# Row maxima of two attentions: the causal mask added in a fused VectorE operation for each head, keys and queries projected once, and new orders on four engines

## The chip, the cores and the metric

The kernel runs on one core of a Trainium2 chip. The metric is the device time of that core in microseconds (us), the median of the runs; lower is better.

## The reference, cut to what matters

Two layers, each an attention and a feed-forward part, run on x of shape (16, 512, 128), so 16 batches of 512 tokens of 128 channels. The feed-forward part of layer 0 has an attention of its own, so the kernel has three attentions.

- Layer 0, attention ("dense" below): 16 heads of 64 channels. `scores = k q^T` for each head, the entries above the diagonal replaced by -1e10, divided by 8, softmax over the last axis, then v and an output projection of 1024 to 128 channels.
- Layer 0, feed-forward ("block" below): a layer norm, a depthwise causal convolution of width 3, and an attention of 16 heads of 8 channels. Its keys and queries are turned: `q * cos + rotate_half(q) * sin`, where `rotate_half` swaps the halves of a head's 8 channels and negates one. Scores above the diagonal are -1e30. Then a layer norm, a router that picks one of 4 experts for each token, and that expert's gated network of 512 inner channels.
- Layer 1, attention ("L1" below): a flash attention over blocks of 64 keys with a running maximum and a sum of its own for each block.
- Layer 1, feed-forward: three linear maps of 352 inner channels with activations and weights rounded to 4 bits in blocks of 16.

What the change touches in it:

```
# layer 0, attention
scores = einsum('bach,baCh->bacC', k, q)
masked = tril(scores) - 1e10 * (1 - mask);  attn = softmax(masked / sqrt(64))
# layer 0, feed-forward, its attention
q = q * cos + rotate_half(q) * sin;  k = k * cos + rotate_half(k) * sin
scores = where(causal, q k^T / sqrt(8), -1e30);  p = softmax(scores)
```

## The kernel before, in words

**Streams.** One step of the kernel handles one batch of 512 tokens in each of five streams, which are at different batches: *early* (two batches ahead: first layer norm, convolution, projection of the block's keys and queries), *ahead* (one ahead: the block's attention), *dense* and *after* (the batch itself: dense attention, experts, norms between), and *behind* (one back: all of layer 1). `pipeline` runs 19 such steps, the first and last ones with only some of the streams.

**Orders.** Each compute engine walks a list that is written out by hand, `ORDERS["pe"]` (TensorE), `"dve"` (VectorE), `"act"` (ScalarE), `"pool"` (GpSimd), lines 141 to 243. An entry such as `("scores", 3, 1)` calls the engine's part of that step, which first waits on semaphores that the other engines' parts raise. Nothing overtakes within an engine, so the place in the list decides what stands behind a wait. SyncE (SP) issues loads and stores in an order of its own, which the change leaves as it is.

**Dense scores.** A unit `("scores", p, t)` is a pair p of two heads and a query tile t of 128 rows; it has 128 (t+1) key columns for each head, so 8 pairs x 4 tiles = 32 units a batch. TensorE computes both heads into two banks of PSUM (L1584) and then adds the mask of the diagonal tile by one matmul for each head of an identity and an upper-triangular constant (`ident_b`, `up_b`, L1587). VectorE takes the negated maximum of both heads in one reduction (L1210) into `nma`. ScalarE waits for it (L872), takes the exponent of each head with that bias and sums it in the same instruction (L877). Two pairs of banks take turns for the scores and for `("kq", p)`, so the next unit but one waits for ScalarE. `("v", p)` and `("z", p)` are the values and the product with them, `("ao")` the output projection (L1656).

**Block scores, first pass.** `("row_max", u)`: 44 units a batch, since units of narrow tiles hold up to four heads in one bank (for four heads: 1 unit of tile 0, 2 of tile 1, 4 of tile 2, 4 of tile 3, so 11). TensorE computes scores from the stacked keys and queries `kst`, `qst` (L1702) and adds the same mask by a matmul for each head (L1704), into banks 5 and 6 in turn; VectorE reduces a unit in one operation (L1275) into `nmx`. When all are done, `("shift_rows")` turns the negated maxima with TensorE, VectorE splits them in three bf16 parts, and three DMAs of SP put them into three extra rows of `qst`. The second pass, `("exps", u)`, computes the scores transposed, with the shift in the same matmul (L1721) and its own mask matmul (L1723, left as it is), ScalarE takes the exponent, and `("attend", g, j)` multiplies with the values.

**Block keys and queries.** `("project", z, k)`, z = 0, 1 for the two of them: TensorE multiplies `hc` by `wrot[2z]` for k = 0 and by `wrot[2z+1]`, the same weight with its halves of channels swapped, for k = 1, both times into bank 4 (L1680). VectorE multiplies the one by the cosine and the other by the sine table and adds (L1252, L1255). `("split", z)` splits the result in bf16 parts, and SP loads them into `qst` and `kst` as the stacked rows, 18 DMAs a batch (L671).

**Around it.** `("block_max1")` and `("running_max1")` are the maxima of the L1 attention on VectorE; its scores come from `("scores1", 0..7)` on TensorE and ScalarE. After them GpSimd subtracts the running maximum in four operations (`("shift1", 0..3)`, L739), VectorE computes the differences `dm` of the running maxima (its own `("shift1", 3)`, L1396), ScalarE takes exponents and VectorE sums them (`("sum1", 0..3)`). `("project1")` is the L1 output projection (L1852), behind the sum over heads `("mix1", 1)` and VectorE's evacuation of it (L1424). `("values1")` evacuates the L1 values with their bias (L1371).

Of the kernel before, what the change touches and what calls it, by code (L numbers as in the profile page):

```python
# [14 lines left out]
P = 128  # L15
# [45 lines left out]
def shape_constants():  # L61
# [14 lines left out]
    k[:, K_SIN:K_SIN + T] = np.repeat(np.sin(ang) * sign, HEADS, 0)  # L76
# [9 lines left out]
    carried=1, xnTd_ready=1, avp_psum=8, av_ready=8, kq_psum=8, kq_ready=8, as_psum=32, amax=32, aexp_done=64,  # L86
# [6 lines left out]
    x_loaded=16, xn_ready=4, xh_ready=4, xhT_psum=1, h_ready=1, conv_ready=1, qk_psum=4, rope_read=4,  # L93
# [42 lines left out]
for _p in range(PAIRS):  # L136
# [6 lines left out]
        ("kq", 0), ("divide", 0), ("v", 0), ("divide", 1), ("kq", 1), ("divide", 2), ("scores", 0, 0), ("v",  # L143
        1), ("scores", 0, 1), ("divide", 3), ("scores", 0, 2), ("join",), ("scores", 0, 3), ("project_y",),
        ("kq", 2), ("scores", 1, 0), ("scores", 1, 1), ("scores", 1, 2), ("z", 0), ("project_v",),
        ("transpose3",), ("v", 2), ("scores", 1, 3), ("route",), ("kq", 3), ("scores", 2, 0), ("rank",),
        ("scores", 2, 1), ("scores", 2, 2), ("z", 1), ("v", 3), ("scores", 2, 3), ("kq", 4), ("transpose2",),
        ("keys1",), ("row_max", 0), ("row_max", 1), ("queries1",), ("values1",), ("scores", 3, 0), ("row_max",
        2), ("scores1", 0), ("row_max", 3), ("row_max", 4), ("scores1", 1), ("row_max", 5), ("row_max", 6),
        ("scores1", 2), ("row_max", 7), ("row_max", 8), ("scores1", 3), ("row_max", 9), ("row_max", 10),  # L150
        ("scores1", 4), ("scores1", 5), ("scores", 3, 1), ("scores1", 6), ("row_max", 11), ("row_max", 12),
        ("scores1", 7), ("scores", 3, 2), ("row_max", 13), ("z", 2), ("row_max", 14), ("row_max", 15),
        ("row_max", 16), ("v", 4), ("scores", 3, 3), ("kq", 5), ("row_max", 17), ("row_max", 18), ("row_max",
        19), ("scores", 4, 0), ("row_max", 20), ("scores", 4, 1), ("scores", 4, 2), ("row_max", 21), ("z", 3),
# [127 lines left out]
def build_layers(nc, w, x, consts, out, h_sorted, y_sorted):  # L282
    B = x.shape[0]
    with ExitStack() as ctx:
        def sb(name, shape, dt=F32):
            return ctx.enter_context(nc.sbuf_tensor(name, shape, dt))
# [286 lines left out]

        block = ctx.enter_context(nc.Block())

        PREP_DVE = 42
        PREP_PE = 15
        PREP_ACT = 11

# [1350 lines left out]
```

## Time and profile before

| | |
|---|---|
| runs shown | 3 |
| median | 3572.19 us (3565.97 to 3573.68) |
| span of the profiled execution | 3561.9 us, 53255 instructions |
| time of the profiled execution around its span | not given |
| mean granted TensorE clock over the span | 0.942 of 2.4 GHz |
| `qst<-share_h` (the shift rows' DMA) from issue to landing | 2.2 us, 48 issues |

A profile is one execution, recorded instruction by instruction. PE is TensorE, DVE VectorE, ACT ScalarE, POOL GpSimd, SPq the DMA issues of SyncE; L1584 is line 1584 of the kernel before. The busy shares of a span are means over stretches with different limits, so they are read together with windows of one batch, of which 16 follow one another in the steady part. Matmuls are pipelined: their records overlap, and the start of one to the start of the next is what it takes of the engine.

### The profile page before, as it was taken

Reading aid. Unit: us, or ns where it says so; the run is one execution under the profiler, and the core shown is the slowest. Engines: PE = TensorE matmul, PEld = TensorE weight load, DVE = VectorE, ACT = ScalarE, POOL = GpSimd, SP = SyncE. Lnnn points to the kernel's source line nnn. Section 1 sums busy time; section 2 is a strip of 40 time slices with the busy share of each in tenths; the row PEclk is TensorE's granted clock in tenths of the full one; section 3 lists DMA queues with packets and bytes.
Section 4 is the critical chain, followed back from the end, with each engine's and each line's share of the span. In section 5 each row is a group of like instructions: output and inputs, shape, how many; then the busy total and the mean of one; then the engine's idle time right before and its main releaser. Section 6 shows DMA issues by size and latency. Waiting matters only on the chain.

```text
span 3561.9 us, 53255 instructions
## 1 busy us (share of the span) xinstructions
PE 3055.1 (86%) x19535; PEld 1694.9 (48%) x19535; DVE 2179.6 (61%) x4810; ACT 1777.2 (50%) x4252; POOL 858.2 (24%) x1140
## 2 busy tenths in 40 slices
PE   2689799898989989898988989898898989898764
PEld 1245455454545545454554545454554645454432
DVE  5554665756666675667667666766667576654442
ACT  0255555465545546555555655555554555555421
POOL 0010222313222131322223132312213231221323
PEclk7699999999999999999999999999999999999965
DMA  4130302021020302002030300103030120200000
GB/s 105 20 45 1 53 2 44 13 31 26 8 49 2 45 13 37 19 11 46 2 46 11 42 15 18 39 2 55 2 44 12 21 36 2 52 2 12 9 12 3
DMA packets 112900, 89.39 MB, mean 25 GB/s; under 512 B 11202, under 2 KB 107268, under 8 KB 112644
## 3 DMA queue, kind: packets, MB, share of 16 engines
q1 hardware_dynamic: 93956, 70.25, 12.6%
q0 software_dynamic: 4096, 8.40, 0.9%
q10 hardware_dynamic: 14592, 7.34, 0.7%
q8 instruction: 159, 2.61, 0.3%
q14 instruction: 97, 0.79, 0.1%
HBM read 27.05 MB, written 16.19 MB: 12 GB/s over the span
## 4 chain that ended last, share of the span: by engine, by line
PE 67%; DVE 16%; ACT 6%; POOL 4%; issue 3%; DMA 2%; SPq 2%; ACTq 0%; POOLq 0%; DVEq 0%
PE ps L1584 8%; PE ps L1601 7%; PE ps L1742 5%; PE ps L1721 4%; PE ps L1822 4%; DVE nma L1210 4%; PE ps L1561 3%; PE ps L1656 3%; PE ps L1574 3%; PE ps L1645 3%; PE ps L1632 3%; PE ps L1623 3%; PE ps L1702 3%; PE ps L1587 2%; DVE dm L1396 2%
## 5 line engine op out<-in xcount | busy, mean ns | idle before, releaser
L877 ACT ACTIVATE share_a<-ps,nma 128x128 f32<-128x128 f32 (+3 forms) x1024 | 530.7, 525 | 493.8 <-DVE nma L1210 457.8
L1210 DVE TENSOR_REDUCE nma<-ps 128x2 f32<-128x256 f32 (+3 forms) x512 | 420.3, 824 | 376.1 <-PE ps L1587 374.0
L945 ACT ACTIVATE share_z<-ps 128x512 f32<-128x512 f32 (+1 forms) x704 | 372.4, 559 | 355.6 <-PE ps L1723 223.0
L1275 DVE TENSOR_REDUCE nmx<-ps 128x1 f32<-128x384 f32 (+3 forms) x704 | 426.6, 634 | 182.5 <-PE ps L1704 180.6
L722 POOL TENSOR_TENSOR vn<-va,rla 128x512 f32<-128x512 f32 x128 | 133.5, 1043 | 1395.9 <-DVE rla L1181 1395.9
L1702 PE MATMUL ps<-kst,qst 96*128 96x128 bf16 (+3 forms) x1024 | 275.3, 319 | 116.0 <-DVE nmx L1275 77.5
L1601 PE MATMUL ps<-share_a,vn 128*64 128x512 f32 (+3 forms) x2048 | 318.2, 454 | 23.5 <-POOL vn L722 22.4
L1721 PE MATMUL ps<-qst,kst 99*128 99x512 bf16 (+3 forms) x1024 | 257.7, 305 | 41.7 <-DMA qst<-share_h 23.7
L798 POOL TENSOR_TENSOR share_s<-share_s 128x352 f32<-128x352 f32 (+1 forms) x80 | 80.4, 1006 | 830.1 <-DVE share_s L1084 830.1
L1584 PE MATMUL ps<-kq_odd 64*128 64x128 f32 (+3 forms) x1024 | 215.2, 497 | 50.0 <-ACT share_a L877 48.1
L1561 PE MATMUL ps<-xnTd,wkqT 128*128 128x512 f32 x512 | 251.0, 613 | 0.0
L1584 PE MATMUL ps<-share_g 64*128 64x128 f32 (+3 forms) x1024 | 229.1, 527 | 10.0 <-ACT share_a L877 4.7
L1601 PEld LDWEIGHTS ps<-share_a,vn 128*64 128x64 f32 x2048 | 140.1, 141 | 199.6 <-issue 132.0
L1704 PE MATMUL ps<-up_b,ident_b 128*128 128x128 bf16 x1024 | 206.6, 229 | 0.0
L1721 PEld LDWEIGHTS ps<-qst,kst 99*128 99x128 bf16 x1024 | 99.5, 98 | 222.2 <-ACT share_z L945 99.4
L1702 PEld LDWEIGHTS ps<-kst,qst 96*128 96x128 bf16 x1024 | 102.2, 100 | 213.5 <-DVE nmx L1275 142.1
L877 ACT ACTIVATION_READ_ACCUMULATOR share_a<-ps,nma 128x1 f32 x1024 | 203.8, 199 | 0.0
L1742 PE MATMUL ps<-share_z,vones 128*32 128x512 f32 (+3 forms) x2048 | 188.8, 445 | 11.0 <-ACT xnTd L921 7.7
L1723 PE MATMUL ps<-low_b,ident_b 128*128 128x128 bf16 x1024 | 195.3, 221 | 0.0
L1587 PEld LDWEIGHTS ps<-up_b,ident_b 128*128 128x128 bf16 x1024 | 59.0, 98 | 244.9 <-issue 230.8
L1822 PE MATMUL ps<-share_q,share_s 128*128 128x512 f32 x256 | 151.0, 673 | 28.4 <-ACT share_s L982 24.6
L1574 PE MATMUL ps<-wvT,xnTd 128*128 128x128 f32 x1024 | 144.1, 284 | 36.5 <-ACT share_z L882 35.4
(250 smaller groups left out, 5812.2 us busy)
## 6 DMA issues: line engine op xcount, KB each, us to landing
qst<-part SPq DMA_DIRECT2D x144, 128.0 KB
kst<-part SPq DMA_DIRECT2D x144, 128.0 KB
share_r<-h_sorted SPq DMA_DIRECT2D x16, 448.0 KB, 3.5
y_sorted<-share_a ACTq DMA_DIRECT2D x16, 448.0 KB, 3.0
xin<-in_L_attn_x SPq DMA_DIRECT2D x16, 256.0 KB, 3.9
xk<-xn SPq DMA_DIRECT2D x16, 256.0 KB, 16.1
xres<-in_L_attn_x SPq DMA_DIRECT2D x16, 256.0 KB, 13.5
out<-xn SPq DMA_DIRECT2D x16, 256.0 KB, 17.1
```

What stands on the lines that cost most here:

```text
L877: activation(pa[:, h % 4, OFF[t]:OFF[t] + P * (t + 1)], ps[:, b + k, 0:P * (t + 1)], ACT.Exp, bias=nma[:, h, t:t + 1], accum_out=la[:, h, ...
L945: activation(pt[:, n % 2, h % 4:h % 4 + k, 0:wd], src, ACT.Exp, scale=SCALE_B)\
L1210: v.tensor_reduce(nma[:, 2 * p:2 * p + 2, t], ps[:, b:b + 2, 0:P * (t + 1)], AX.X, ALU.max, negate=True).then_inc(amax, 1)
L1275: v.tensor_reduce(nmx[:, h:h + k, t], src, AX.X, ALU.max, negate=True).then_inc(bmax_ready, 1)
L1561: ins = mm(ps[:, b + z, :], wkqT[:, z, 2 * DA * p:2 * DA * (p + 1)], xnTd[:, :], start=True, stop=True)
L1574: ins = mm(ps[:, 4, tile(t)], xnTd[:, tile(t)], wvT[:, 2 * DA * p:2 * DA * (p + 1)], start=True, stop=True)
L1584: mm(ps[:, b + k, 0:P * (t + 1)], kq[p % 2][rows, 0, tile(t)], kq[p % 2][rows, 1, 0:P * (t + 1)], start=True, stop=False)
L1601: ins = mm(ps[DA * k:DA * k + DA, 4, 0:P * (t + 1)], vn[:, h % 4, t, :], pa[:, h % 4, OFF[t]:OFF[t] + P * (t + 1)], start=(t == NT - 1), s ...
L1702: mm(ps[:, b, o:o + wd], qst[0:SHIFT_ROW, h, tile(t)], kst[0:SHIFT_ROW, h, 0:wd], start=True, stop=False)
L1721: mm(ps[:, b, o:o + wd], kst[0:SHIFT_ROW + PARTS, h, tile(j)], qst[0:SHIFT_ROW + PARTS, h, j * P:T], start=True, stop=False)
L1742: ins = mm(ps[32 * k:32 * k + 32, 4, j * P:T], vones[:, c0:c0 + 32], pt[:, n % 2, k, 0:T - j * P], start=(j == 0), stop=(j == NT - 1))
L1822: mm(ps[:, 7, :], qbd[:, 2 * p:2 * p + 2, :].rearrange("c h q -> c (h q)"), k1T, start=True, stop=False)
```

## The change

For a masked row maximum VectorE gets one operation for each head and tile, `masked_min`: it reads the scores from PSUM, negates them (`scale=-1.0`), adds a causal table `causal_b` (its last 128 columns the mask, the others zero), writes the sum back over the scores in PSUM, and gives the minimum over the row as the accumulator. That minimum is the negated row maximum, as before. The mask matmuls of both first passes (L1587, L1704) go. A dense unit has two such operations instead of one reduction (64 a batch instead of 32); a `row_max` unit has one for each of its heads (64 a batch instead of 44). ScalarE reads the negated, masked scores with `scale=-1.0`, and waits for the minimum of each head by itself instead of for both.

Keys and queries of the block are projected once (`wqk`); `rotate_half` is done by VectorE, which multiplies each half of the partitions of the projection by the sine table of the other half (the table is stored rolled by 64 rows).

All four orders are rewritten. The diff, with the orders cut to the places named in this text (z, project1, shift_rows, ao and exps at the end of the dense scores; running_max1, shift1 and sum1; split):

```diff
-    carried=1, xnTd_ready=1, ..., as_psum=32, amax=32, aexp_done=64,
+    carried=1, xnTd_ready=1, ..., as_psum=32, amax=64, aexp_done=64,
-    x_loaded=16, ..., conv_ready=1, qk_psum=4, rope_read=4,
+    x_loaded=16, ..., conv_ready=1, qk_psum=2, rope_read=6,
-    k[:, K_SIN:K_SIN + T] = np.repeat(np.sin(ang) * sign, HEADS, 0)
+    k[:, K_SIN:K_SIN + T] = np.roll(np.repeat(np.sin(ang) * sign, HEADS, 0), P // 2, 0)
 ORDERS pe:
-        ... ("row_max", 41), ("row_max", 42), ("z", 6), ("scores", 7, 3), ("row_max", 43), ("mix1", 1), ("project1",),
-        ("shift_rows",), ("z", 7), ("sort",), ("exps", 0), ("exps", 1), ("ao",), ("gate", 0), ("value", 0), ...
+        ... ("scores", 7, 3), ("row_max", 40), ("z", 6), ("mix1", 1), ("row_max", 41), ("row_max", 42), ("z", 7), ("project1",),
+        ("row_max", 43), ("sort",), ("shift_rows",), ("ao",), ("exps", 0), ("exps", 1), ("gate", 0), ("exps", 2), ...
 ORDERS dve:
-        ... ("block_max1", 1), ("running_max1",), ("scores", 3, 2), ("row_max", 13), ("row_max", 14), ("row_max", 15),
-        ("row_max", 16), ("shift1", 3), ("sum1", 0), ("sum1", 1), ("scores", 3, 3), ("sum1", 2), ("sum1", 3), ("row_max", 17), ...
+        ... ("scores", 3, 2), ("block_max1", 1), ("running_max1",), ("row_max", 14), ("shift1", 3), ("sum1", 0),
+        ("sum1", 1), ("sum1", 2), ("sum1", 3), ("row_max", 15), ("row_max", 16), ("scores", 3, 3), ("row_max", 17), ...
-        ... ("gate", 5), ("value", 5), ("project", 1, 1), ("split", 1), ("up1", 2), ..., ("round_h", 3, 2), ("down1",),
+        ... ("project", 1), ..., ("up1", 2), ..., ("round_h", 3, 2), ("split", 1), ("down1",),
 ORDERS pool:
-        ... ("norm", 2), ("scatter",), ("shift1", 0), ...
+        ... ("scatter",), ("norm", 2), ("shift1", 0), ...
 VectorE:
+            def masked_min(t, at, dst):
+                return v.tensor_tensor_reduce(out=at, in0=at, in1=causal_b[:, T - P * (t + 1):T], scale=-1.0,
+                                              scalar=3e38, op0=ALU.add, op1=ALU.min, accum_out=dst)
                 def scores(p, t):
-                    v.tensor_reduce(nma[:, 2 * p:2 * p + 2, t], ps[:, b:b + 2, 0:P * (t + 1)],
-                                    AX.X, ALU.max, negate=True).then_inc(amax, 1)
+                    for k in range(2):
+                        masked_min(t, ps[:, b + k, 0:P * (t + 1)], nma[:, 2 * p + k, t:t + 1]).then_inc(amax, 1)
                 def row_max(u):
-                    src = ps[:, 5 + u % 2, 0:k * wd].rearrange("p (k w) -> p k w", w=wd)
-                    v.tensor_reduce(nmx[:, h:h + k, t], src, AX.X, ALU.max, negate=True).then_inc(bmax_ready, 1)
+                    for n in range(k):
+                        ins = masked_min(t, ps[:, 5 + u % 2, n * wd:(n + 1) * wd], nmx[:, h + n, t:t + 1])
+                    ins.then_inc(bmax_ready, 1)
-                def project(z, k):
+                def project(z):
-                    v.tensor_tensor(rope[:, k, :], ps[:, 4, :], (cosT, sinT)[k], ALU.mult).then_inc(rope_read, 1)
-                    if k:
-                        dve.wait_ge(rope_read, count(nn, EARLY["rope_read"], 2 * z + 2))
-                        link_e(v.tensor_tensor(rope[:, 0, :], rope[:, 0, :], rope[:, 1, :], ALU.add))
+                    v.tensor_tensor(rope[:, 0, :], ps[:, 4, :], cosT, ALU.mult).then_inc(rope_read, 1)
+                    v.tensor_tensor(rope[low, 1, :], ps[high, 4, :], sinT[high, :], ALU.mult).then_inc(rope_read, 1)
+                    v.tensor_tensor(rope[high, 1, :], ps[low, 4, :], sinT[low, :], ALU.mult).then_inc(rope_read, 1)
+                    dve.wait_ge(rope_read, count(nn, EARLY["rope_read"], 3 * z + 3))
+                    link_e(v.tensor_tensor(rope[:, 0, :], rope[:, 0, :], rope[:, 1, :], ALU.add))
 ScalarE, scores:
-                    act.wait_ge(amax, count(i, DENSE["amax"], 4 * p + t + 1))
+                        act.wait_ge(amax, count(i, DENSE["amax"], 8 * p + 2 * t + k + 1))
-                                   bias=nma[:, h, t:t + 1], accum_out=la[:, h, t:t + 1]).then_inc(aexp_done, 1)
+                                   bias=nma[:, h, t:t + 1], scale=-1.0, accum_out=la[:, h, t:t + 1]).then_inc(aexp_done, 1)
 TensorE, scores (row_max alike):
-                        mm(ps[:, b + k, 0:P * (t + 1)], kq[p % 2][rows, 0, tile(t)], kq[p % 2][rows, 1, 0:P * (t + 1)],
-                           start=True, stop=False)
-                    for k in range(2):
-                        ins = mm(ps[:, b + k, tile(t)], ident_b[:, :], up_b[:, :], start=False, stop=True)
+                        ins = mm(ps[:, b + k, 0:P * (t + 1)], kq[p % 2][rows, 0, tile(t)],
+                                 kq[p % 2][rows, 1, 0:P * (t + 1)], start=True, stop=True)
 TensorE, project:
-                    mm(ps[:, 4, :], wrot[:, 2 * z + k, :, :].rearrange("c d h -> c (d h)"), hc[:, :],
+                    mm(ps[:, 4, :], wqk[:, z, :, :].rearrange("c d h -> c (d h)"), hc[:, :],
```

## Rows read from the trace of the kernel before

**Rows 1.** The page: busy time of each engine, share of the span, instructions.
```profile
PE 3055.1 (86%) x19535; PEld 1694.9 (48%) x19535; DVE 2179.6 (61%) x4810; ACT 1777.2 (50%) x4252; POOL 858.2 (24%) x1140
```

**Rows 2.** The page: the chain of waits that ended last, by engine.
```profile
PE 67%; DVE 16%; ACT 6%; POOL 4%; issue 3%; DMA 2%; SPq 2%; ACTq 0%; POOLq 0%; DVEq 0%
```

**Rows 3.** Windows of one batch: us; busy PE, PEld, DVE, ACT, POOL; PEclk, DMA, GB/s.
```profile
1602.00:1644.00 42.00, 37.05 (x222) 20.55 (x218) 27.34 (x98) 24.08 (x64) 2.08 (x2) 1.00 0.56 74
1644.00:1662.00 18.00, 16.27 (x91) 8.20 (x90) 11.76 (x18) 5.50 (x10) 3.26 (x4) 1.00 0.00 1
1662.00:1681.00 19.00, 12.02 (x60) 5.36 (x60) 18.02 (x22) 11.11 (x25) 11.96 (x12) 0.91 0.17 53
1681.00:1733.00 52.00, 49.74 (x339) 25.85 (x339) 32.96 (x60) 27.98 (x81) 18.07 (x35) 0.97 0.00 1
1733.00:1806.60 73.60, 70.44 (x521) 44.12 (x518) 45.08 (x104) 42.19 (x87) 18.24 (x20) 1.00 0.06 14
```

**Rows 4.** Waits of PE, whole kernel: us in total, times, longest us.
```profile
PE ps L1584 <- ACT share_a L877: 52.8, 67, 3.2
...
PE ps L1852 <- DVE share_q L1424: 24.2, 16, 1.6
PE ps L1721 <- DMA qst<-share_h: 23.7, 12, 3.8
```

**Rows 5.** Timeline of PE: start us, us, engine, line, operation, count.
```profile
1610.10 0.28 PE L1587 MATMUL ps<-up_b,ident_b 128*128 128x128 bf16 x2
1610.22 0.61 PE L1754 MATMUL ps<-ident,share_r 128*128 128x128 f32 x4
...
1644.55 0.22 PE L1704 MATMUL ps<-up_b,ident_b 128*128 128x128 bf16 x1
1644.61 0.22 PE L1702 MATMUL ps<-kst,qst 96*128 96x128 bf16 x1
...
1760.61 1.07 PE L1680 MATMUL ps<-hc,wrot 128*128 128x512 f32 x2
1761.52 1.02 PE L1623 MATMUL ps<-wgv,share_a 128*128 x2
```

**Rows 6.** Groups of DVE by line and form: busy us, mean ns | idle before, releaser.
```profile
L1275 DVE TENSOR_REDUCE nmx<-ps 128x1 f32<-128x512 f32 x256 | 169.7, 679 | 22.7 <-PE ps L1704 21.2
L1275 DVE TENSOR_REDUCE nmx<-ps 128x1 f32<-128x384 f32 x256 | 133.1, 550 | 30.8 <-PE ps L1704 30.4
...
L1252 DVE TENSOR_TENSOR kq_odd<-ps,tab 128x512 f32<-128x512 f32 x64 | 44.1, 690 | 41.8 <-PE ps L1680 41.2
```

**Rows 7.** Timelines of DVE and ACT: two reductions; an exponent's accumulator read.
```profile
1686.52 1.28 DVE L1275 TENSOR_REDUCE nmx<-ps 128x1 f32<-128x512 f32 x2
...
1609.41 0.19 ACT L877 ACTIVATION_READ_ACCUMULATOR share_a<-ps,nma 128x1 f32 x1
1609.51 0.36 ACT L877 ACTIVATE share_a<-ps,nma 128x128 f32<-128x128 f32 x1
```

**Rows 8.** Timelines of POOL and DVE: the L1 subtractions and `dm`; an earlier overlap.
```profile
1666.72 7.47 POOL L739 TENSOR_TENSOR share_s<-share_s,rm 128x1024 f32<-128x1024 f32 x4
...
1669.33 4.94 DVE L1396 TENSOR_TENSOR dm<-rm 128x56 f32<-128x56 f32 x1
...
1646.30 1.90 POOL L730 TENSOR_TENSOR share_s<-q1T,tab 128x1024 f32<-128x1024 f32 x1 [12.06 <-ACT q1T L978]
...
1647.47 0.69 DVE L1371 TENSOR_TENSOR share_q<-ps,b1bc 128x512 f32<-128x512 f32 x1 [1.02 <-PE ps L1813]
```

**Rows 9.** Timeline of PE: the output projection.
```profile
1736.83 7.36 PE L1656 MATMUL ps<-woT,share_z 128*128 128x128 f32 x64
```

**Rows 10.** SP's queue; a window (columns as rows 3); PE: the stacked keys' load.
```profile
1802.68 6.10 SPq L671 DMA_DIRECT2D qst<-part  x9
...
1844.00:1846.00 2.00, 1.51 (x4) 0.38 (x2) 2.00 (x5) 0.89 (x3) 0.00 (x0) 1.00 0.24 75
...
1848.45 0.22 PE L1702 MATMUL ps<-kst,qst 96*128 96x128 bf16 x1
```

More of the change, by code:

```diff
@@ L148 @@
[L148 to L152, printed above, removed]
@@ new lines @@
+        ("row_max", 36), ("row_max", 37), ("v", 7), ("probs_T1", 1, 2), ("scores", 7, 0), ("scores", 7, 1),
+        ("row_max", 38), ("probs_T1", 1, 3), ("row_max", 39), ("scores", 7, 2), ("scores", 7, 3), ("row_max",
+        40), ("z", 6), ("mix1", 1), ("row_max", 41), ("row_max", 42), ("z", 7), ("project1",), ("row_max",
+        43), ("sort",), ("shift_rows",), ("ao",), ("exps", 0), ("exps", 1), ("gate", 0), ("exps", 2), ("exps",
+        3), ("value", 0), ("exps", 4), ("transpose_xq",), ("gate", 1), ("exps", 5), ("exps", 6), ("value", 1),
@@ L204 @@
[L204 to L208 removed]
+        ("divide", 0), ("divide", 1), ("scores", 0, 0), ("divide", 2), ("scores", 0, 1), ("divide", 3),
@@ new lines @@
+        ("take_over",), ("scores", 0, 2), ("scores", 0, 3), ("project_y",), ("begin",), ("ln3_stats",),
+        ("norm", 0), ("scores", 1, 0), ("ln3_root",), ("scores", 1, 1), ("scores", 1, 2), ("ln3_apply",),
+        ("scores", 1, 3), ("ln2_stats",), ("norm", 1), ("scores", 2, 0), ("route",), ("scores", 2, 1),
+        ("scores", 2, 2), ("place",), ("scores", 2, 3), ("ln2_root",), ("ln2_apply",), ("scores", 3, 0),
+        ("row_max", 0), ("row_max", 1), ("values1",), ("row_max", 2), ("row_max", 3), ("row_max", 4),
@@ new lines @@
+        36), ("row_max", 37), ("scores", 7, 0), ("scores", 7, 1), ("row_max", 38), ("norm", 6), ("scores", 7,
+        2), ("scores", 7, 3), ("row_max", 39), ("norm", 7), ("row_max", 40), ("row_max", 41), ("mix1", 1),
+        ("project1",), ("row_max", 42), ("row_max", 43), ("round_x", 0), ("shift_rows",), ("round_x", 1),
+        ("round_x", 2), ("ln0_stats",), ("ln0_root",), ("add_ao",), ("ln0_apply",), ("gate", 0),
+        ("ln1_apply",), ("value", 0), ("conv",), ("gate", 1), ("value", 1), ("gate", 2), ("up1", 0), ("value",
@@ L209 @@
+        2), ("round_h", 0, 0), ("project", 0), ("split", 0), ("gate", 3), ("round_h", 0, 1), ("value", 3),
+        ("round_h", 0, 2), ("gate", 4), ("value", 4), ("up1", 1), ("round_h", 1, 0), ("project", 1),
+        ("round_h", 1, 1), ("round_h", 1, 2), ("gate", 5), ("value", 5), ("up1", 2), ("gate", 6), ("value",
+        6), ("round_h", 2, 0), ("round_h", 2, 1), ("round_h", 2, 2), ("up1", 3), ("round_h", 3, 0),
+        ("round_h", 3, 1), ("round_h", 3, 2), ("split", 1), ("down1",),
     ],
```

179 lines of the change are left out of this document (79 added, 100 removed), and 18 rows, old and new, of the table act.

## The prediction

> **What bounds the kernel now.** I read five views in this order. The page's busy shares: TensorE is busy 86% of the span, VectorE 61%, ScalarE 50% [rows 1]. The chain that ended last lies 67% on TensorE and 16% on VectorE [rows 2], so the sum has to be made on TensorE, except in stretches where VectorE ends last. So I cut one steady batch, the 204.6 us from its first keys at 1602 to those of the next, into its stages [rows 3]. There the reader sees three kinds. At 1681-1733 and 1733-1806.6 TensorE is the bound (49.7 of 52 us, 70.4 of 73.6) and VectorE has room (33.0 and 45.1). At 1662-1681 VectorE is the bound: 18.0 of 19 us, while TensorE has 12.0 and its granted clock falls to 0.91. At 1602-1644 and 1644-1662 both wait for one another: TensorE 37.1 of 42 and 16.3 of 18, VectorE 27.3 and 11.8. Last, the list of TensorE's waits gives what single waits cost over the whole kernel [rows 4].
>
> **Masks off TensorE.** The ends of matmuls in the trace overlap, so I go from start to start. The two mask matmuls of one score unit take 1610.22 - 1610.10 = 0.12 us, one mask matmul of a row maximum takes 1644.61 - 1644.55 = 0.06 us [rows 5]. A batch has 8 pairs x 4 tiles = 32 score units (3.84 us) and 64 head tiles of row maxima (3.84 us). **Projection.** A 128x512 fp32 matmul stands as two records and takes 1761.52 - 1760.61 = 0.91 us [rows 5]; four a batch become two, 1.82 us. Together 9.5 us a batch, 152 us in 16 batches, 4.3% of the span: the most that TensorE can give back by itself.
>
> **The fused operation on VectorE.** The trace has none, so I build it from the nearest rows. A reduction of 512 columns takes 679 ns and one of 384 takes 550: 1.01 ns a column [rows 6]. Two of 512 back to back take 1.28 us, the second one 0.68, so the first holds the engine 0.60 us: 0.08 us beside its columns [rows 7]. A sum of one PSUM and one SBUF operand of 512 columns, which writes to SBUF, takes the same 690 ns [rows 6], so I price the streaming of the new operation like the old reduction. What no row shows is that it writes back into the PSUM it reads: below, that can save nothing (the columns still pass once); above, I take twice the streaming (a rival below). The running minimum also has to be written out. The nearest rows are ScalarE's: its accumulator read stands in the trace as an instruction of its own, 0.19 us long, and the next one starts 0.10 us after it [rows 7]. I take 0.10 us for each new operation, with 0 (no such instruction) and 0.19 as ends.
> By the Trainium skill, "VectorE: DVE Perf Modes", section "Two Vector instructions with no wait between them", an operation that also writes out its accumulator is two instructions; nothing in this trace shows one on VectorE, and by it the sum stands as I make it.
> Scores go from 32 two-head reductions to 64 operations: 32 x 0.08 + 64 x 0.10 = 9.0 us a batch. Row maxima go from 44 to 64: 20 x 0.08 + 64 x 0.10 = 8.0. The rotary step has four operations for each of z = 0, 1 instead of three; a half-partition one of 512 columns priced like the whole one [rows 6], back to back, is 2 x 0.6 = 1.2 us. VectorE thus gains 18 us on 135. Where that falls decides.
>
> **Stage by stage, us a batch.**
> 1602-1644: 12 score units lose 12 x 0.12 = 1.4 on TensorE. VectorE's added 24 x 0.10 + 12 x 0.08 = 3.4 lies in its 14.7 idle. -1.4.
> 1644-1681: row maxima 0 to 16 (27 head tiles, 17 units) and the 4 units of pair 3. VectorE gets 14 more operations and 35 accumulator reads: 14 x 0.08 + 35 x 0.10 = 4.6. Units 0 to 10 (5 x 0.08 + 16 x 0.10 = 2.0) lie in the 6.2 us that it idles before 1662; if that cover were gone they would cost 2.0. The other 2.6 are on the path, and TensorE's masks there give nothing back. +2.6.
> The same stretch, new order: the subtraction `dm` now follows the running maximum with one row maximum between, instead of three to four and a score maximum. GpSimd's four subtractions run 1666.72-1674.19 and `dm`, issued at 1669.33, ends at 1674.27, with the last of them [rows 8]. Issued about 2.3 us earlier it blocks VectorE's queue 2.3 us longer; behind it stand four sums, then row maxima 15 and 16, on which TensorE's next units wait. The operations that used to fill these 2.3 us still have to run. +2.3.
> By the Trainium skill, "SBUF — State Buffer", section "Who interferes with whom", an operation with two SBUF inputs contends with GpSimd, and the first to issue holds the port for its whole instruction; that would be a wait of one subtraction. The row differs, the wait lasted to the fourth, and I go by the row; by the page alone the +2.3 would be nothing.
> The new operation itself has one SBUF operand: the sum at 1647.47 ran 0.69 us inside a GpSimd instruction (1646.30-1648.20) [rows 8], so I price no block for it.
> 1681-1733: TensorE loses 16 x 0.12 + 37 x 0.06 = 4.1. VectorE gets 26 x 0.08 + 69 x 0.10 = 9.0, so 42.0 of the some 46.4 us that are left: covered, barely. -4.1. TensorE's wait for the sum over heads before `project1`, 24.2 us in 16 [rows 4], now has row maxima 41, 42 and the last z ahead of it. -1.5.
> 1733-1806.6: projections, -1.8, with the rotary's 1.2 in VectorE's 28 idle. TensorE's wait for the shift rows' DMA, 23.7 us [rows 4], now has the output projection (7.4 us [rows 9]) in front of it instead of behind the first two exponent units; from the transpose VectorE needs one rounding step and four short ones and the DMA 2.2 us (the table of the profile), which fits. -1.5.
> Sum: -1.4 + 2.6 + 2.3 - 4.1 - 1.5 - 1.8 - 1.5 = -5.4 us, x 16 = -86 us.
> At nothing I price: ScalarE's scale of -1 and its second wait in a unit (the first head's exponent may start one operation earlier, and the second operation, 0.70 us at 512 columns, is about as long as that exponent; behind it queue evacuations that TensorE awaits, and nothing of them is later); TensorE's wait of projection 1 for three rotary reads, long past by then; the split of z = 1 at VectorE's end, since the load it feeds can't be issued before the last exponent unit anyway [rows 10]; the shorter set-up (three instructions less, ends from 2 us less to 2 more).
> The profiled span is 3561.9 us and the page gives no time around it; the median of the runs, 3572.2, lies 10.3 above. 3572.2 - 86 = **3486 us**.
>
> **Rivals.**
> A, slower: writing into PSUM halves the new operation. 40,960 columns a batch x 1.01 ns = 41 us on VectorE. At 1681-1733 that is 23 us on 42.0 where 46.4 are left, +19; in the stretch before +6; some 25 us a batch, +400: 3890. For it: no operation of VectorE in this trace writes PSUM. Against: nothing shows such a limit either. It decides early: with x us more for an operation, 19 of them lie on the path before 1681 and 69 after, with 4.4 us of room: 19x + 69x - 4.4 = 5.4, x = 0.11. From 0.81 us for 512 columns, start to start, against my 0.70, the kernel is slower. At the accumulator's upper end (0.09 more) it is 19 x 0.09 + (69 x 0.09 - 4.4) = 3.5 us a batch, 3542.
> B, no change: the VectorE stretch is longer than priced. 0.91 in 19 us is some 3.4 us at the 1.2 GHz level after TensorE stood idle [rows 3]. If it idles twice as long there, another 3.4 us at half pace (1.7) and some 3.5 us of row maxima that now come after the sums instead of before take the 5.4 back: 3572. Against: TensorE has other units to run.
> C, capped: row maximum 0 needs the stacked keys. Their load is issued from 1802.68, the DMA engines fall quiet by 1846, the first row maximum starts at 1848.45 [rows 10]: 2.4 us of room. If the first stage speeds up more than that, it waits there; at worst its 1.4 us are lost: 3508.
> D, more: no accumulator instruction (19 x 0.10 = 1.9 a batch) and `dm` no longer than before (2.3): 3486 - 67 = 3419; the waits of scores for ScalarE, 52.8 us in all [rows 4], could shrink too, since the first head's exponent starts earlier: to 3405.
>
> **How the numbers follow.** Forecast 0.45, A 0.16, B 0.12, C 0.12, D 0.15. The range reaches from D's end, 3405, past the accumulator's upper end (3542) to 3600, where A's mild part is in; A's rest and a little below 3405 stay out. 0.2% (7 us) is what the three runs, 3566 to 3574, can tell. Faster: forecast, C, D and a quarter of B, 0.75. Same: 0.05 of B. Slower: A and the rest of B, 0.20.
>
> **What would show it.** Steps right: TensorE's start-to-start sum 9.5 us a batch smaller, no mask matmuls but those of the exponents; 2048 fused operations, 0.69 us at 512 columns, each followed by about 0.10; `dm` near 7 us and ending with the fourth GpSimd subtraction; the waits before `project1` and for the shift rows gone; the last stage some 3 us shorter. Wrong: fused operations well over 0.8 us; VectorE near full at 1681-1733; a wait for the stacked keys each batch; TensorE's clock lower for longer after the sums.

## The result, and the profile after

The changed kernel takes 3378.1 us (median of 4 runs, 3370.9 to 3390.1) against 3572.9 us before: ratio 0.9462, 95% interval 0.9432 to 0.9492. It is faster, as forecast, but by 195 us where 86 were forecast, and it lies below the range (3405 to 3600). The profiled execution has a span of 3378.3 us; before, 3561.9.

The page of the changed kernel, busy time of each engine (as [rows 1]) and the chain that ended last (as [rows 2]):

```profile
PE 2893.4 (86%) x17423; PEld 1612.7 (48%) x17423; DVE 2296.7 (68%) x7719; ACT 1738.4 (51%) x4252; POOL 870.8 (26%) x1140
...
PE 56%; DVE 13%; issue 8%; POOL 8%; DMA 7%; ACT 4%; SPq 4%; POOLq 0%; DVEq 0%; ACTq 0%
```

TensorE lost 2112 instructions (2048 masks, 64 records of 32 projections) and 162 us of busy time; VectorE gained 117 us in all: `dm` takes 53 us less (76.8 to 23.7), everything else 170 more, 11 a batch where 18 were forecast. TensorE's share of the chain fell from 67% to 56%, and "issue", time in which an engine waits for nothing that the profile shows, rose from 3% to 8%.

One batch in windows (columns as [rows 3]): first keys to first row maximum, to the end of the L1 scores, to the end of the four sums, to `project1`, to the next keys:

```profile
1702.20:1742.90 40.70, 35.31 (x203) 19.59 (x199) 28.80 (x138) 22.63 (x62) 2.23 (x3) 1.00 0.58 77
1742.90:1761.10 18.20, 15.18 (x69) 6.78 (x67) 15.06 (x59) 7.21 (x15) 7.01 (x7) 1.00 0.18 55
1761.10:1775.30 14.20, 6.97 (x32) 3.54 (x31) 10.45 (x15) 7.36 (x15) 7.69 (x5) 0.73 0.00 1
1775.30:1822.00 46.70, 46.32 (x266) 22.91 (x268) 35.65 (x152) 30.10 (x87) 18.51 (x37) 0.94 0.00 1
1822.00:1896.70 74.70, 70.86 (x527) 45.94 (x523) 52.50 (x119) 40.56 (x86) 19.09 (x20) 0.98 0.05 12
```

The third is the one to read: the stretch of the sums was 19 us and is 14.2. VectorE, which bound it before with 18.02 us of work, has 10.45 there and now idles too. Of the difference `dm` gives 3.3 us; most of the rest is row and score maxima that the new order puts outside the stretch.

TensorE's waits in the changed kernel (as [rows 4]):

```profile
PE ps L1589 <- ACT share_a L876: 89.7, 38, 5.7
...
PE ps L1711 <- issue: 41.6, 15, 2.9
...
PE ps L1723 <- DMA qst<-share_h: 3.8, 1, 3.8
```

The wait before `project1` (24.2 us in 16) has all but gone, and so has nearly all of that for the shift rows' DMA (23.7). In their place stand 2.9 us a batch before the turn of the shift rows (L1711), and the waits of scores for ScalarE grew from 52.8 to 89.7.

VectorE, the fused operations back to back (timeline):

```profile
1775.82 0.73 DVE L1028 CUSTOM_DVE_ANT_0 ps<-ps,causal_b 128x512 f32<-128x512 f32 x1
1776.47 0.14 DVE L1028 DVE_READ_ACCUMULATOR2_ANT nma<- 128x1 f32 x1
1776.47 0.73 DVE L1028 CUSTOM_DVE_ANT_0 ps<-ps,causal_b 128x512 f32<-128x512 f32 x1
```

From start to start 0.65 us at 512 columns, where 0.70 was forecast and 0.60 is the old reduction [rows 7]: writing back into PSUM and the accumulator's read, an instruction of its own, together add 0.05 us.

Stages of a steady batch, us, means over 11 batches, worked out from the starts of TensorE's matmuls: A first keys to first row maximum, B to the end of the last L1 score, C to the first matmul of the output projection or of an exponent unit (whichever is first), D to the next keys. The shift rows' wait lies in C, so the forecast's -1.5 for it is counted there. The kernels below the line are those of the next section.

| kernel | A | B | C | D | sum |
|---|---|---|---|---|---|
| before | 42.7 | 17.8 | 74.8 | 70.3 | 205.6 |
| changed | 41.3 | 18.5 | 66.9 | 68.5 | 195.2 |
| forecast of the difference | -1.4 | B and C together -2.2 | | -1.8 | -5.4 |
| measured difference | -1.4 | +0.7 | -7.9 | -1.8 | -10.4 |
| --- | | | | | |
| e4, before with scatter first | 42.8 | 17.8 | 70.9 | 70.5 | 202.0 |
| e5, new operations, scatter first | 43.6 | 17.8 | 72.9 | 70.3 | 204.5 |
| e10, old row maxima, new orders | 41.5 | 18.7 | 70.5 | 68.0 | 198.7 |
| e7, changed with zero masks | 41.5 | 18.7 | 71.0 | 68.3 | 199.5 |
| e9, changed, GpSimd busy | 42.2 | 18.2 | 69.5 | 68.1 | 198.0 |
| e12, loads late | 41.6 | 18.6 | 64.2 | 67.7 | 192.1 |
| e13, sums interleaved | 41.7 | 18.3 | 64.8 | 68.2 | 193.0 |

So the step that missed lies in C. Thirteen steady steps at -10.4 are 135 of the 184 us of the spans' difference; the other 49 are in the three steps that fill the pipeline and the three that drain it, 18 of them from the first keys to the second (178.1 us before, 159.7 now).

### The profile page after: what moved, and what is told of

The parts are those of the page before. It is cut to its first block, busy times and chain, and to the rows that moved or that the text cites. A ratio compares the mean times of both kernels' runs of the same rounds, so it can differ in the third digit from the quotient of the medians.

```text
span 3378.3 us, 51928 instructions
## 1 busy us (share of the span) xinstructions
PE 2893.4 (86%) x17423; PEld 1612.7 (48%) x17423; DVE 2296.7 (68%) x7719; ACT 1738.4 (51%) x4252; POOL 870.8 (26%) x1140
## 4 chain that ended last, share of the span: by engine, by line
PE 56%; DVE 13%; issue 8%; POOL 8%; DMA 7%; ACT 4%; SPq 4%; POOLq 0%; DVEq 0%; ACTq 0%
PE ps L1589 6%; PE ps L1824 5%; PE ps L1604 5%; PE ps L1659 4%; DMA yg<-y_sorted,place_i 4%; PE ps L1566 4%; DVE ps L1028 4%; PE ps L1723 4%; PE ps L1744 4%; POOL share_s L738 4%; PE ps L1705 3%; PE ps L1626 3%; PE ps L1635 3%; SPq L670 3%; PE ps L1648 3%
## 5 line engine op out<-in xcount | busy, mean ns | idle before, releaser
L1028 DVE CUSTOM_DVE_ANT_0 ps<-ps,causal_b 128x384 f32<-128x384 f32 (+3 forms) x2048 | 949.9, 519 | 256.7 <-PE ps L1705 172.3
L1705 PE MATMUL ps<-kst,qst 96*128 96x128 bf16 (+3 forms) x1024 | 252.0, 329 | 86.0 <-DMA kst<-part 44.1
L1566 PE MATMUL ps<-xnTd,wkqT 128*128 128x512 f32 x512 | 284.3, 683 | 29.7 <-ACT share_a L876 29.7
L1705 PEld LDWEIGHTS ps<-kst,qst 96*128 96x128 bf16 x1024 | 85.9, 101 | 263.9 <-issue 138.4
L1589 PE MATMUL ps<-share_g 64*128 64x128 f32 (+3 forms) x1024 | 206.0, 488 | 2.6 <-ACT share_a L876 0.7
L1744 PE MATMUL ps<-share_z,vones 128*32 128x512 f32 (+3 forms) x2048 | 172.7, 442 | 1.4 <-ACT share_z L944 0.8
L1589 PEld LDWEIGHTS ps<-kq_odd 64*128 64x128 f32 x1024 | 81.3, 194 | 188.9 <-ACT share_a L876 119.2
L981 ACT COPY share_s<-ps 128x512 f32<-128x512 f32 x128 | 75.0, 586 | 184.0 <-PE ps L1826 184.0
L738 POOL TENSOR_TENSOR share_s<-share_s,rm 128x1024 f32<-128x1024 f32 x64 | 119.7, 1901 | 175.8 <-DVE rm L1391 175.8
L1566 PEld LDWEIGHTS ps<-xnTd,wkqT 128*128 128x128 f32 x512 | 99.8, 213 | 113.9 <-issue 79.2
```

The costliest lines, as they stand in the source:

```text
L738: nc.gpsimd.tensor_tensor(two, two, peak.unsqueeze(2).to_broadcast([P, 2 * NFB, FLASH]), ALU.subtract).then_inc(sub1_ready, 1)
L1028: return v.tensor_tensor_reduce(out=at, in0=at, in1=causal_b[:, T - P * (t + 1):T], scale=-1.0, scalar=3e38, op0=ALU.add, op1=ALU.min, acc ...
L1566: ins = mm(ps[:, b + z, :], wkqT[:, z, 2 * DA * p:2 * DA * (p + 1)], xnTd[:, :], start=True, stop=True)
L1589: ins = mm(ps[:, b + k, 0:P * (t + 1)], kq[p % 2][rows, 0, tile(t)], kq[p % 2][rows, 1, 0:P * (t + 1)], start=True, stop=True)
L1705: ins = mm(ps[:, b, o:o + wd], qst[0:SHIFT_ROW, h, tile(t)], kst[0:SHIFT_ROW, h, 0:wd], start=True, stop=True)
L1744: ins = mm(ps[32 * k:32 * k + 32, 4, j * P:T], vones[:, c0:c0 + 32], pt[:, n % 2, k, 0:T - j * P], start=(j == 0), stop=(j == NT - 1))
```

## The experiments

Differences between kernels below are differences of their ratios to the kernel before, times 3573 us; each ratio's interval is 0.0012 to 0.0032 to either side, so a difference of two is known to about 10 to 15 us.

**e1: the operations without the orders.** The changed kernel with the order lists of before (a projection stands at the place of its first half on TensorE, of its second on VectorE).

```diff
-ORDERS = <after>
+ORDERS = <before>, ("project", z, 0), ("project", z, 1) -> ("project", z)
```

> All operations of the change (fused row maxima, one projection), but the four orders of the kernel before. Theory ops: the gain is the work taken off TensorE (9.5 us a batch, 152 in all) and the fused operation is cheap: most of the 195 us is here, 3573 to 3400-3430. Theory orders: the operations alone give no more than the forecast did (about -86, 3486), and the new orders give the rest. For the subtraction dm, whose 1.66 us (4.95 before) freed VectorE: if it is its predecessor on VectorE (a fused operation with its accumulator read) that lets it in early, it is 3.5 us or less here; if it is what GpSimd did just before its subtractions, it stays near 4.9.

Measured: 3565.3 us, ratio 0.9991 (0.9974 to 1.0007): no change. `dm` takes 4.39 us on average. Both theories fall short: all that TensorE is relieved of gives nothing in the old orders. TensorE's waits for the row maxima grew from 77.5 to 106.9 us, those for the normalized values from 22.4 to 43.6.

**e2: the orders without the operations.**

```diff
-ORDERS = <before>
+ORDERS = <after>, ("project", z) -> ("project", z, 0), ("project", z, 1)
```

> The four new orders with the operations of the kernel before (mask matmuls, reductions, two projections for each of keys and queries). Theory ops: little from the orders alone, within 20 us of 3573. Theory orders: 60 to 120 us faster, 3450 to 3510. For dm: by its predecessor on VectorE (here a plain reduction) it stays at 5 us or more; by GpSimd's state (here idle before its subtractions, as in the changed kernel) it ends with the first subtraction, under 2 us.

Measured: 3525.4, 0.9876 (0.9845 to 0.9907), -44 us, between the two theories. `dm` takes 1.48 us on average with plain reductions ahead of it, so its predecessor on VectorE is not what holds it. The two halves of a projection now follow one another on TensorE and wait for VectorE (56.8 us in all), which e10 avoids; so -44 is less than the orders can give by themselves.

**e3: the projection alone**, in the old orders.

```diff
-mm(ps[:, 4, :], wrot[:, 2 * z + k, :, :] ..., hc[:, :], ...)
+mm(ps[:, 4, :], wqk[:, z, :, :] ..., hc[:, :], ...)
```

> Only the projection is changed (two matmuls and eight VectorE operations a batch instead of four and six); masks and orders as before. By the forecast's term -1.8 us a batch, 29 in all: 3544. Rival: it lies beside ScalarE's exponents in the last stage and gives under 7 us.

Measured: 3558.7, 0.9970 (0.9958 to 0.9982): -11 us, 0.7 a batch instead of 1.8, between forecast and rival.

**e4: one entry of GpSimd's order.**

```diff
 pool: ("norm", 1), ("spread_queries1",),
-("norm", 2), ("scatter",), ("shift1", 0), ...
+("scatter",), ("norm", 2), ("shift1", 0), ...
```

> The kernel before with one entry of GpSimd's order moved: scatter ahead of norm 2, so that GpSimd waits idle for the running maximum instead of coming from its indirect DMAs. If GpSimd's state decides how long dm is held, dm falls from 4.95 to under 2.5 us and VectorE gets some 2 to 3 us a batch, 30 to 50 us in all (3525 to 3545). If the predecessor on VectorE decides, dm stays at about 4.9 us and the time within 10 us of 3573.

Measured: 3514.5, 0.9854 (0.9826 to 0.9882), -52 us. `dm` fell from 4.95 to 0.76 us. These lines matter most: in the kernel before, the batch whose `dm` was issued soonest of those that were held; then the kernel of e4 (POOL x4 is GpSimd's four subtractions, DVE is `dm`).

```profile
3304.29 0.96 POOL L781 DMA_INDIRECT h_sorted<-xh,place_i  x1 [0.31 <-issue]
3305.27 7.46 POOL L739 TENSOR_TENSOR share_s<-share_s,rm 128x1024 f32<-128x1024 f32 x4
3305.47 7.35 DVE L1396 TENSOR_TENSOR dm<-rm 128x56 f32<-128x56 f32 x1
```

```profile
1645.40 7.48 POOL L740 TENSOR_TENSOR share_s<-share_s,rm 128x1024 f32<-128x1024 f32 x4 [4.73 <-DVE rm L1387]
...
1648.47 0.76 DVE L1397 TENSOR_TENSOR dm<-rm 128x56 f32<-128x56 f32 x1
```

Issued 0.20 us into the first subtraction, `dm` was held for all four; issued 3.07 us into them, it ended with the second (1649.2). The bracket in the second fence tells the difference: there GpSimd stood idle, waiting for the running maximum. Before, the first subtraction follows the last indirect DMA within 0.03 us.

**e5: new operations, scatter first.** e1 with the edit of e4.

> The new operations with the old orders of TensorE, VectorE and ScalarE, and only GpSimd's new order (scatter ahead of norm 2). Theory dm: what held the operations' gain back with the old orders is VectorE's stretch of the sums; with dm released early they now pay: dm under 2 us, 3565 to 3440-3480, well over the 53 us that the same entry gave with the old operations. Rival (additive): the entry gives its 53 us again and no more, 3512. Rival (other orders needed): under 30 us.

Measured: 3533.0, 0.9897 (0.9868 to 0.9927), -34 us against e1, with `dm` at 1.11 us. The entry gives less than with the old operations (52); the theory that `dm` alone held the operations back falls. The orders of TensorE, VectorE and ScalarE are needed as well: C is 72.9 here, 2.0 more than in e4, so in the old orders the fused operations cost time.

**e6: scatter back behind norm 2 in the changed kernel.**

```diff
-("scatter",), ("norm", 2), ("shift1", 0), ...
+("norm", 2), ("scatter",), ("shift1", 0), ...
```

> The changed kernel with one entry of GpSimd's order moved back: scatter behind norm 2, which ends near 1755.7, so that its indirect DMAs run to about 1761 and GpSimd still idles some 4 us before the subtractions. If GpSimd standing idle at the subtractions' wait is what lets dm in, dm stays at 1.66 us and the time within 10 us of 3378. If indirect DMAs as the last thing ahead of the subtractions are what shuts dm out, dm rises to 7 us, and the time by 5 us a batch, 3440 to 3470.

Measured: 3372.0, 0.9456 (0.9430 to 0.9483): the same as the changed kernel. GpSimd issues its indirect DMAs last, and then idles:

```profile
1759.46 0.96 POOL L782 DMA_INDIRECT h_sorted<-xh,place_i  x1 [0.30 <-issue]
1764.72 7.47 POOL L740 TENSOR_TENSOR share_s<-share_s,rm 128x1024 f32<-128x1024 f32 x4 [4.30 <-DVE rm L1393]
...
L1403 DVE TENSOR_TENSOR dm<-rm 128x56 f32<-128x56 f32 x16 | 23.7, 1481 | 0.1
```

So indirect DMAs that end 4.3 us earlier do not shut `dm` out: it stays short (1.48 us on average, groups by line). Nor is the moved entry what makes GpSimd idle here. Its `norm` 2 starts 10.5 us before the subtractions (1754.23), in the kernel before 6.2 (1660.48), so there is idle time with `scatter` on either side of it.

**e7: zero masks put back on TensorE.**

```diff
 mm(ps[:, b, o:o + wd], qst[...], kst[...], start=True, stop=False)
+ins = mm(ps[:, b, o + t * P:o + wd], ident_b[:, :], causal_b[:, 0:P], start=False, stop=True)
```

> The changed kernel with TensorE's mask matmuls put back, of zeros: nothing is computed by them, TensorE has its 7.7 us a batch again. If the gain is TensorE's work, it is slower than the changed kernel by 5.5 us a batch or more (the forecast's terms -1.4 and -4.1), 3465 to 3500. Rival: TensorE waits elsewhere anyway and they cost under 2 us a batch, below 3410.

Measured: 3450.3, 0.9677 (0.9650 to 0.9704): 77 us slower than the changed kernel, 4.8 a batch where 5.5 or more were expected, nearly all in C (71.0 against 66.9). A is the same.

**e8: the shift rows ahead of the sort.**

```diff
 pe:  -("z", 6), ("mix1", 1), ("row_max", 41), ("row_max", 42), ("z", 7), ("project1",), ("row_max", 43), ("sort",),
-("shift_rows",), ("ao",), ("exps", 0), ("exps", 1),
+("z", 6), ("row_max", 41), ("mix1", 1), ("row_max", 42), ("row_max", 43), ("z", 7), ("shift_rows",), ("project1",),
+("sort",), ("exps", 0), ("exps", 1), ("ao",),
 dve: -("mix1", 1), ("project1",), ("row_max", 42), ("row_max", 43), ("round_x", 0), ("shift_rows",),
+("mix1", 1), ("row_max", 42), ("row_max", 43), ("project1",), ("shift_rows",), ("round_x", 0),
```

> The changed kernel with the end of the dense scores reordered on TensorE and VectorE: row maxima 42 and 43 ahead of project1, the turn of the shift rows (shift_rows) ahead of the sort, the output projection behind the first two exponents. In the changed kernel TensorE stands 2.9 us before shift_rows in each batch, behind the register loads that end the sort. If it is these loads, they now lie beside the shift rows' DMA, and 2 to 3 us a batch go, 3330 to 3350. Rival: the wait is row maximum 43 on VectorE; then 1 us a batch or less, 3362 to 3378.

Measured: 3383.7, 0.9482 (0.9458 to 0.9505): no gain. The 2.9 us before L1711 went, but with the output projection behind the exponents the shift rows' DMA lies open, 47.5 us in 16 waits. One wait was traded for the other, which leaves the cause of the 2.9 us open; e12 settles it.

**e9: GpSimd kept busy up to its subtractions**, in the changed kernel.

```diff
-("scatter",), ("norm", 2), ("shift1", 0), ...
+("norm", 2), ("scatter",), ("shift1", 0), ...
 def scatter():
+    pool.wait_ge(s1_ready, count(prv, BEHIND["s1_ready"], 7))
```

> The changed kernel with scatter behind norm 2 and, in the steps with an L1 stream, behind the seventh of the eight L1 score evacuations too, so that GpSimd comes to its subtractions busy, as in the kernel before; nothing else differs. If GpSimd idling at the wait is what lets dm in, dm is held to the end of the fourth subtraction again, 7 us instead of 1.66. Theory dm (the missed step of the forecast is dm, +2.3 instead of -3.3): some 4 to 6 us a batch come back, 3440 to 3475. Rival (with the new orders the stretch waits for GpSimd's subtractions and ScalarE's exponents anyway): under 25 us, below 3400.

Measured: 3418.9, 0.9570 (0.9542 to 0.9597): 39 us slower than the changed kernel, between the two expectations. `dm` takes 6.8 us again:

```profile
1787.70 0.96 POOL L784 DMA_INDIRECT h_sorted<-xh,place_i  x1 [0.30 <-issue]
1788.69 7.46 POOL L740 TENSOR_TENSOR share_s<-share_s,rm 128x1024 f32<-128x1024 f32 x4
...
1788.52 7.72 DVE L1405 TENSOR_TENSOR dm<-rm 128x56 f32<-128x56 f32 x1
```

Here `dm` was issued 0.17 us before the first subtraction, while the last indirect DMA ran, and still ended with the fourth. The subtractions also start 0.57 us behind the running maximum instead of 0.07, which can be 8 of the 39 us at most.

**e10: old row maxima, all else changed.** Mask matmuls and plain reductions as before; new projection and all new orders.

> New orders and new projection with the row maxima of the kernel before (mask matmuls, plain reductions). It stands against the changed kernel for all that the fused operation does. Theory masks: 75 to 90 us slower than the changed kernel, 3450 to 3470, as little as mask matmuls of zeros cost. Rival (the fused operation also starts ScalarE's exponents earlier, so it gives more): 3475 to 3510. Rival (its 18 us a batch on VectorE eat part of the masks' gain): 3400 to 3445.

Measured: 3431.9, 0.9611 (0.9584 to 0.9637): 53 us slower than the changed kernel and 24 faster than e7, which has the masks and the fused operations. So with the new orders the masks are worth 77 us, and what else the fused operations change (more time on VectorE, a wait for each head on ScalarE) costs 24 of them, net. The orders with the new projection, without any of the row maxima's change, give 139.

**e12: register loads at their gates.**

```diff
 def sort():
-    for j in range(SORTED):
-        expert[j] = pe.value_load(expert_i[0:1, j:j + 1], ...)
 def gate(j):
+    expert[j] = pe.value_load(expert_i[0:1, j:j + 1], ...)
```

> The changed kernel with TensorE's seven register loads (the experts' numbers), which now end the sort, put one by one ahead of the gate that uses them. If the 2.9 us that TensorE stands before shift_rows are these loads, that wait goes, the granted clock of the next stretch (0.61 now) stays at 1.0, and 2 to 4 us a batch go: 3315 to 3345. If a load stalls TensorE as long wherever it stands, 3370 to 3385.

Measured: 3320.7, 0.9298 (0.9270 to 0.9326): 59 us faster than the changed kernel. TensorE around the turn of the shift rows, the changed kernel and then e12:

```profile
1824.33 0.93 PE L1615 MATMUL ps<-ident,share_r 128*128 128x128 f32 x7
1828.17 0.32 PE L1711 MATMUL ps<-ident,nmx 128*128 128x128 f32 x1 [2.92 <-issue]
1828.38 9.01 PE L1659 MATMUL ps<-woT,share_z 128*128 128x128 f32 x64
...
1825.30:1828.20 2.90, 0.03 (x1) 0.04 (x1) 1.13 (x5) 1.33 (x2) 0.00 (x0) 1.00 0.02 6
1828.20:1832.00 3.80, 3.80 (x21) 3.76 (x22) 3.14 (x10) 0.00 (x0) 0.15 (x1) 0.61 0.06 13
```

```profile
1612.75 0.93 PE L1615 MATMUL ps<-ident,share_r 128*128 128x128 f32 x7
1613.84 0.33 PE L1710 MATMUL ps<-ident,nmx 128*128 128x128 f32 x1 [0.16 <-DVE nmx L1028]
1614.01 7.32 PE L1658 MATMUL ps<-woT,share_z 128*128 128x128 f32 x64
...
1613.84:1617.64 3.80, 3.80 (x34) 3.80 (x35) 3.50 (x10) 1.22 (x2) 0.00 (x0) 1.00 0.06 13
```

Seven loads held TensorE for 2.9 us behind the seven transposes of the sort. After it stood idle the granted clock was 0.61 for the next 3.8 us, so the output projection took 9.0 us instead of 7.3. At their gates the loads lie beside matmuls, where only one wait of this kind is left (0.3 us), and both are gone: 2.8 + 1.7 = 4.5 us a batch, of which 3.7 reach the end.

**e13: the sums interleaved.**

```diff
 act: -("scores1", 7), ("shift1", 0), ("scores", 3, 1), ("z", 2), ("shift1", 1), ("shift1", 2), ("shift1", 3), ("scores", 3, 2),
+("scores1", 7), ("scores", 3, 1), ("scores", 3, 2), ("z", 2), ("shift1", 0), ("shift1", 1), ("shift1", 2), ("shift1", 3),
 dve: -("shift1", 3), ("sum1", 0), ("sum1", 1), ("sum1", 2), ("sum1", 3), ("row_max", 15), ("row_max", 16), ("scores", 3, 3),
+("shift1", 3), ("row_max", 15), ("sum1", 0), ("row_max", 16), ("sum1", 1), ("scores", 3, 3), ("sum1", 2), ("sum1", 3),
```

> The changed kernel with two edits of orders: ScalarE takes the exponents of scores (3,1) and (3,2) and the evacuation of z 2 ahead of the first L1 exponent, in the 5.3 us that it idles for GpSimd; VectorE takes row maxima 15 and 16 and the maxima of scores (3,3) between the four sums, in the 3 us that it idles there. If TensorE's 5.2 us wait for ScalarE in this stretch is the order alone, 3 to 6 us a batch go: 3280 to 3330. If the stretch is bound by the chain subtraction, exponent, sum, 3360 to 3380.

Measured: 3346.5, 0.9384 (0.9352 to 0.9416): -28 us, 1.7 a batch, between the two expectations. The same 14.2 us after the last L1 score hold more work (compare the third window above):

```profile
1746.30:1760.50 14.20, 9.35 (x37) 3.84 (x37) 12.73 (x25) 9.02 (x20) 7.69 (x5) 0.77 0.00 1
```

TensorE is still idle for 4.9 of them. By the code the chain of subtraction, exponent and sum is what is left; no run takes it apart.

**e14: both edits, e12 and e13.**

> The changed kernel with the register loads ahead of their gates and the sums interleaved, both edits together. If the two stalls are separate, the gains add: 57 and 32 us, 3378 to 3285-3295. If one hides behind the other, 3305 to 3320.

Measured: 3296.8, 0.9226 (0.9199 to 0.9252): 84 us faster than the changed kernel, where 59 and 28 add to 87. The two stalls are separate. Like e12 and e13, this kernel is faster than both kernels of the case.

**e15: both edits, `dm` first.**

```diff
-("running_max1",), ("row_max", 14), ("shift1", 3), ("row_max", 15), ...
+("running_max1",), ("shift1", 3), ("row_max", 14), ("row_max", 15), ...
```

> As the kernel with both edits, with dm directly behind the running maximum on VectorE, where it is issued before GpSimd's first subtraction runs (in the last step of both kernels it stood there and took 0.22 us). If VectorE's 1.4 us at dm are on the path, some 10 to 22 us less than both edits, 3265 to 3280; if the exponents bound the stretch, the same within 7 us.

Measured: 3296.6, 0.9238 (0.9220 to 0.9256): the same as e14. `dm` takes 0.22 us in each batch, and the 1.4 us that VectorE saves in a steady batch are not on the path here.

**e16: new front, old end.** The lists of before from the exponents on, on TensorE, VectorE and ScalarE; all else as in the changed kernel.

> The changed kernel's operations, GpSimd's new order, the new orders of TensorE, VectorE and ScalarE up to the sort, and from there (exponents, attend, experts, projections) the old ones. If the end's order carries what is left, it loses 40 us or more against the changed kernel, 3418 to 3450. If the front carries it, 3378 to 3400.

Measured: 3497.8, 0.9806 (0.9790 to 0.9823): 123 us slower than the changed kernel, beyond both expectations. C is 4.2 us a batch longer: TensorE waits 61.9 us for the shift rows' DMA, because the output projection is no longer ahead of the exponents. D is 2.3 longer, 37 us in all; A and B take 1.6 more. The end's order carries much of what the other runs leave open, though not by one wait. That 123 us exceed what is left below may be because a front and an end that were not made for each other also lose; no run separates that.

## Why the prediction was wrong

The terms of the forecast, and what the runs show (us over the whole kernel):

| term | forecast | measured | by |
|---|---|---|---|
| masks off TensorE (stages A and C) | -88 | -77 | e7 against changed |
| fused operations on VectorE | +42 | +24 | e7 against e10 |
| `dm` | +37 | -39 | changed against e9 |
| projection | -29 | -11 | e3, in the old orders |
| waits before `project1` and for the shift rows | -48 | the other orders, -89 | what is left |
| sum | -86 | -192 | the ratio, 0.9462 |

The rows of the right columns come from different surroundings (e1 and e2 show that operations and orders are worth far more together than apart), so the last is a remainder, not a measurement. Two things it hides. The forecast's +37 for `dm` is against the 4.95 us of the kernel before, the -39 against e9, which holds `dm` as long as forecast; what that longer hold costs lies in the last row. And how the last two rows share their -100 (e10's 139 less the 39 of `dm`) is not shown: in the new orders the projection is worth 95 us by e10 against e2, but e2's halves wait for VectorE (its D is 74.7 us, against 68.0 in e10).

**The step that failed first is `dm`.** The forecast read the row right (`dm` is held to the end of GpSimd's fourth subtraction [rows 8]) and took it for a constant: issue earlier, hold longer, +2.3. It did not ask what GpSimd does just before its subtractions. In the kernel before it comes straight from its indirect DMAs; in the changed one it has been idle for 9.4 us when the running maximum comes, and `dm` ends with the first subtraction:

```profile
1765.09 7.48 POOL L738 TENSOR_TENSOR share_s<-share_s,rm 128x1024 f32<-128x1024 f32 x4 [9.44 <-DVE rm L1391]
...
1765.41 1.66 DVE L1401 TENSOR_TENSOR dm<-rm 128x56 f32<-128x56 f32 x1
```

Instead of 4.95 + 2.3 us VectorE is held 1.66. What that is worth shows in e9, the changed kernel with `dm` held as the forecast had it: 3419 us, 67 below the forecast. So `dm` is 39 of the 106 us between the two sums. The larger part is the second step that failed: what the new orders give was priced as two waits. With the projection and the longer hold of `dm`, -29 - 48 + 37 = -40 us were forecast and -100 are measured, and no run takes these 60 us apart. The masks gave 11 us less than forecast, the fused operations cost 18 less.

The single entry of GpSimd's order, `scatter` ahead of `norm` 2, which the forecast did not price either, is worth 52 us to the kernel before (e4). In the changed kernel it is worth nothing (e6), since the other orders leave GpSimd idle without it.

In all four kernels that hold `dm` to the fourth subtraction (before, e1, e3, e9) the first one follows an indirect DMA within 0.03 us; in the others GpSimd idles for 4.3 us or more. GpSimd busy with something else, or idle for less, was not run, so the lack of idle time and an indirect DMA directly ahead are not told apart, and why `dm` is then kept out across the ends of GpSimd's own instructions no run shows. The instruction ahead of it on VectorE is excluded by e2, and the time of issue by two rows: 0.20 us into the first subtraction held to the fourth, 0.32 us into it released at its end.

By the Trainium skill, "SBUF — State Buffer", section "Who interferes with whom", whoever issues first has the shared port for its whole instruction and the other waits until it finishes. The forecast set this aside for the row. In the changed kernel the trace agrees with it: 1.66 us, to the end of the subtraction that was running. In the kernel before and in e9 it does not: `dm` waited to the end of the fourth subtraction, in e9 though it was issued 0.17 us ahead of the first.

**The waits.** Both named waits went, as forecast. But the new order puts the sort, with its seven register loads, ahead of the turn of the shift rows, where the sort used to stand beside the DMA's wait. Of the -1.5 for the shift rows nothing is left: 2.9 us of stall and 1.7 us of slower clock take its place, 59 us (e12). The forecast looked at where the shift rows' DMA was moved and not at what was moved ahead of it. What the orders give in spite of it is more than was priced: the step from the first keys to the second lost 18 us, 8 of them with the old row maxima too (169.7 us in e10).

**Stages A and D: right size by luck.** In A -1.4 was put down to the masks; e10 keeps them, and has the same A (41.5), while e1 and e5 without them have 43.4 and 43.6. The orders shorten it. In D -1.8 was put down to the projection; e3 gives 0.7 for it, and the changed kernel's D contains a slower clock without which it is 67.7 (e12).

**The fused operation.** Its size was right to 0.05 us at 512 columns; the accumulator's read was priced at 0.10 us and costs at most the 0.05 that are added in all. By the Trainium skill, "VectorE: DVE Perf Modes", section "Two Vector instructions with no wait between them", such an operation is two instructions; the trace agrees, the read stands as a row of 0.14 us. "Covered, barely" was too careful in the changed kernel, where VectorE has 35.65 of the 46.7 us behind the sums and 42.0 of 46.4 were forecast. With the old orders the operations gave nothing (e1).

**The rivals.** A (halved speed in PSUM) is excluded: 0.65 us, below its threshold of 0.81. C did not come: the wait for the stacked keys is 44.1 us in 3, 37.9 of them one wait in the startup. B's condition came true, more than twice over, and still did not decide: the granted clock is 0.73 over 14.2 us, some 7.7 us at the lower level (1.2 GHz) where 3.4 were before. D named one part of the miss, `dm` no longer than before, and priced it at nothing gained; it gains.

## What to carry to other kernels

When an operation waits long for another engine, ask what that engine did just before: here the wait was long where GpSimd came straight from its indirect DMAs and short where it had been idle, and one moved entry in its list was worth 52 us to the kernel before. In a diff that rewrites orders, price every entry that moves ahead of a critical one, register loads included, and take work and orders together: here the operations alone gave 0 us, the orders alone 44 (139 with the new projection), and all together 195. A wait called "issue" on the engine that bounds the kernel is worth an experiment of its own; here it was the cheapest gain left (59 us).

## What the runs showed of the hardware that was not expected

VectorE's small operation on two SBUF operands is held for 1.66 us beside four GpSimd subtractions when GpSimd had been idle for 4.3 us or more before them (e6 and the changed kernel), and for 7.35 to 7.72 us, to the end of the fourth, when they follow an indirect DMA at once. Seven register loads between the sort's transposes and the next matmul hold TensorE for 2.9 us, and the idle time is paid a second time: the granted clock is 0.61 in the 3.8 us after it, some 3.0 of them at the 1.2 GHz level, and 1.00 where the loads lie beside matmuls.
